# Masked attention: the value mixes of two key tiles issued in one run of eight

## The diff under test

In `pe_half` the mixes of the two key tiles, which stood after fill 2 and after fill 7, are issued back to back after fill 5. Scores 1 now follow fill 3, and scores 2 follow the mixes. Nothing else differs: the same instructions, buffers and semaphores.

```diff
             before = (Q, 0) if p == 1 else (Q - 1, 1)
             pe_fill(pe, Q, p, 0, 2)
             pe_scores(pe, Q, p, 0)
-            pe_fill(pe, Q, p, 2, 3)
+            pe_fill(pe, Q, p, 2, 4)
+            pe_scores(pe, Q, p, 1)
+            pe_fill(pe, Q, p, 4, 6)
             if before[0] >= 0:
-                pe_mix(pe, *before, 0)
-            pe_fill(pe, Q, p, 3, 5)
-            pe_scores(pe, Q, p, 1)
-            pe_fill(pe, Q, p, 5, 6)
+                for kc in range(2):
+                    pe_mix(pe, *before, kc)
             pe_scores(pe, Q, p, 2)
             pe_fill(pe, Q, p, 6, 8)
-            if before[0] >= 0:
-                pe_mix(pe, *before, 1)
             pe_scores(pe, Q, p, 3)
```

## What the kernel has to compute

```python
# per batch entry b and head h; q, k, v are 512 x 16 slices of the projected rows
s = q @ k.T                                  # 512 x 512 scores
s = where(mask == 0, very_negative, s)       # masked keys
p = softmax(0.25 * s, axis=-1)
o = p @ v                                    # the value mix
x = x + concat_heads(o) @ Wo + bo
```

## The kernel as it stood

| what | value |
|---|---|
| time, median of 3 (range) | 2202.05 us (2200.43 to 2205.87) |
| the profiled execution: its time, its span | 2202.38 us, 2200.7 us |
| mean granted TensorE clock | 0.864 |
| stretch 1290 to 1310 us: TensorE / VectorE / ScalarE busy | 18.80 / 16.86 / 12.41 us of 20 |
| maxima, VectorE L852 | 256 of 680 ns, 157.2 us busy |
| fills, TensorE L721 | 256 of 422 ns |
| scores, TensorE L768 | 256 of 390 ns |
| exponentials, ScalarE L827 | 128 of 1023 ns |
| value mixes, TensorE L783 | 512 of 599 ns, 67.3 us busy |

### Profiler output for the unedited kernel

One profiled execution on the slowest core, in us unless ns is written; L12 is line 12 of the kernel. 1 busy time (PEld: TensorE's weight loads), 2 busy tenths in 40 slices (PEclk: granted clock), 3 DMA queues, 4 the chain that ended last, 5 costly groups with the idle time before them and its releaser, 6 DMA issues. The chain is left out here.

```text
span 2200.7 us, 24034 instructions
## 1 busy us (share of the span) xinstructions
PE 1642.5 (75%) x7935; PEld 1001.0 (45%) x7940; DVE 1130.2 (51%) x1995; ACT 681.2 (31%) x1162; POOL 329.8 (15%) x386
## 2 busy tenths in 40 slices
PE   4778726977889439999763799974999673059997
PEld 3677613763223225666541222234555453036665
DVE  3899766458998351111552788845122365730111
ACT  2000024032777272222232266643222221012221
POOL 2000021023000015311420100000000340013332
PEclk7989867987989759999986699997999895569999
DMA  4000010000000431111225522001000215004441
GB/s 137 0 0 0 0 41 0 13 10 1 1 1 1 165 119 45 45 44 39 72 97 195 110 59 59 1 23 31 0 0 0 81 39 143 30 20 115 114 115 19
DMA packets 109042, 109.34 MB, mean 50 GB/s; under 512 B 35393, under 2 KB 90497, under 8 KB 108705
## 3 DMA queue, kind: packets, MB, share of 16 engines
q1 hardware_dynamic: 99184, 90.37, 13.8%
q0 software_dynamic: 9776, 17.93, 3.8%
HBM read 79.67 MB, written 28.31 MB: 49 GB/s over the span
## 5 line engine op out<-in xcount | busy, mean ns | idle before, releaser
L827 ACT ACTIVATE m_PT<-m_pst 128x1024 f32<-128x1024 f32 x128 | 127.8, 1023 | 121.7 <-PE m_pst L768 121.7
L852 DVE TENSOR_REDUCE m_m<-m_ring 128x1 f32<-128x512 f32 x256 | 157.2, 680 | 15.2 <-PE m_ring L721 13.0
L1123 DVE TENSOR_REDUCE r_mx<-r_ring 128x2 f32<-128x1024 f32 x128 | 151.6, 1217 | 11.4 <-PE r_ring L1001 8.9
L1099 ACT ACTIVATE r_PT<-r_pst 128x512 f32<-128x512 f32 x256 | 136.1, 607 | 66.2 <-PE r_pst L1047 66.1
L721 PE MATMUL m_ring<-m_KA,m_QA 97*128 97x512 bf16 x256 | 95.4, 422 | 53.7 <-DMA m_QA<-m_ones 43.9
L3104 DVE TENSOR_TENSOR ee_y<-ee_py,e_b 128x256 f32<-128x256 f32 x32 | 13.6, 424 | 218.0 <-PE ee_py L3046 218.0
L2243 DVE TENSOR_TENSOR ce_av<-ce_gl,ce_pu 128x512 f32<-128x512 f32 x40 | 27.5, 687 | 181.8 <-ACT ce_gl L2211 181.8
L3036 PE MATMUL ee_ps<-ee_xgT,e_W 128*128 128x512 f32 x256 | 113.3, 601 | 0.9 <-ACT ee_xgT L3074 0.9
L3046 PE MATMUL ee_py<-e_W,ee_hid 128*128 128x256 f32 x512 | 112.6, 381 | 1.2 <-ACT ee_hid L3082 0.8
L3046 PEld LDWEIGHTS ee_py<-e_W,ee_hid 128*128 128x128 f32 x512 | 96.6, 190 | 16.4 <-issue 1.8
L541 PE MATMUL h_pU<-ident,h_prod 128*128 128x128 f32 x512 | 75.8, 320 | 30.2 <-DVE h_prod L492 30.2
(11 more groups left out here) (668 smaller groups left out, 3276.9 us busy)
## 6 DMA issues: line engine op xcount, KB each, us to landing
e_W<-in_L_ffn_W_dram SPq DMA_DIRECT2D x16, 1024.0 KB, 10.0
m_q_rows<-m_pieces SPq DMA_DIRECT2D x24, 256.0 KB
m_k_rows<-m_pieces SPq DMA_DIRECT2D x24, 256.0 KB
m_QA<-m_q_rows SPq DMA_DIRECT2D x16, 384.0 KB
m_KA<-m_k_rows SPq DMA_DIRECT2D x16, 384.0 KB
c_results_by_slot<-ce_ys SPq DMA_DIRECT2D x40, 128.0 KB, 1.7
c_Wg<-in_L_ffn_Wg_dram SPq DMA_DIRECT2D x1, 4096.0 KB, 15.0
c_Wu<-in_L_ffn_Wu_dram SPq DMA_DIRECT2D x1, 4096.0 KB, 25.1
```

The source lines that it names most:

```text
L827: act.activation(PT[:, p, j, :, :].rearrange("p a s -> p (a s)"), pst[:, n % 2, :], ACT.Exp, scale=0.25).then_inc(exp_done, 1)
L852: v.tensor_reduce(m[:, Q % 2, n % 4, n // 4:n // 4 + 1], bank(at), AX.X, ALU.max).then_inc(ring_free, 1)
L1099: act.activation(PT[:, kc, j, :], pst[:, n % 3, :], ACT.Exp, scale=0.25).then_inc(exp_done, 1)
L1123: v.tensor_reduce(mx[:, Q % 2, qt, 2 * pair:2 * pair + 2], ring[:, at % 2, :, :], AX.X, ALU.max).then_inc(place_free, 1)
```

## Expected

VectorE was taken as the limit. Thirteen halves losing 1.0 us and fourteen losing 1.1 us make 28.4 us; added to 2202.05 us this gave 2230 us, range 2217 to 2239.

## Measured

Slower: a run takes 2.0% more time than it did.

The kernel with the change takes 2247.18 us (2241.58 to 2248.82), the kernel before 2201.49 us in the same comparison: a ratio of 1.0199, 95% interval 1.0177 to 1.0222. The change makes the kernel 45.7 us slower. The forecast had the sign and the place, but 28.4 us instead of 45.7, and its range ended at 2239.

What follows compares the result with a forecast made beforehand.

Steps and rivals of the forecast that it cites:

- TensorE's clock was put at nothing: In the stage of the change: every TensorE duration taken as before, no term for a falling clock, so 0 us.
- VectorE is the limit, and one start of a mix less buys nothing: Each half: VectorE sets the pace with 0.61 us maxima; joining saves TensorE 0.1 to 0.2 us, which alone buys nothing.
- The ring runs dry after fill 5: From fill 5 to readable fill 6: TensorE needs 2.9 us, VectorE has 1.83 us of maxima, so idles about 1.1 us.
- In a first half the turned output comes 1.0 us later: First half: output waits on scores behind the long run, ending some 7.0 us after the first maximum instead of 5.98.
- The last two groups cost nothing: Last four halves: only six lighter fills, all ahead of the run of mixes, so their loss was put at 0.
- The rival that TensorE is the limit and the joined runs give 5 to 6 us back: Whole stage: ring never dry, 32 joined runs return 0.15 to 0.2 us each, time 2196 us; chance of faster 0.04.
- The rival that a run of eight is slow in itself, or lowers the clock: Rival from a follow-up, not the main prediction: with runs of four, time returns to about 2202 us; no chance given.

## Looking back

### Why the prediction was wrong

**The main cause.** The change puts TensorE's work of a half where it can't be hidden. In a half TensorE computes eight blocks of scores (the fills 0 to 7), and VectorE takes the maximum of each; VectorE sets the pace, and a ring of three banks keeps TensorE from running ahead of it. Early in a half TensorE therefore stands idle (0.68 us ahead of fill 2 and 0.39 ahead of fill 3, in the first half from 1350.9 us of the changed kernel), and late in the half it has both mixes, two scores and two fills to do. A group of four heads takes 16.16 us instead of 13.79 at the full clock: 2.37 us x 12 groups are 28.4 of the 42.3 us that the stage grew. With the second mix alone put back after the last fill, the group still took 15.19 us, so 1.40 of the 2.37 us come with the first mix behind fill 5 (together with smaller moves of scores, which were not taken apart); joining the second mix to it brings the other 0.97.

**The step that failed: TensorE's clock was put at nothing.** The forecast took every duration of TensorE at the full clock and had no term for a fall. Before, TensorE was busy 139.1 of the 150 us from 1290 to 1440 and its granted clock was 1.00 throughout. With the change it was busy 122.0 us, and in four of the twelve groups the clock fell to 0.50 (1.2 GHz), twice for 6.8 us and twice for 3.4. Each fall came after TensorE had waited 0.73 and 0.68 us in a row, the long ones at the start of a third wait of 0.39 us, the short ones some 1.5 us behind it. Since TensorE is what VectorE waits for in that stretch, it shows in the time: the four groups were longer by 8.8 us. Without these 8.8 us the change would have cost 36.9 us, an estimate from the two figures, and the time would have been 2238 us, inside the range. When the scores of two heads in each half were issued twice, filling idle time and changing no result, no group was longer, the stage was 9.3 us shorter, and the kernel took 2232.31 us (ratio 1.0155, against 1.0199). The Trainium skill, "TensorE: Matmul & The Clock Gate", section "Part 1: The HAM clock gate (the "warmup" mystery)", says of this gate that "the default state is throttled, and activity releases the throttle"; the run with added work agrees, with a clock of 1.00 where the change had 0.94.

**The rest of the difference.** Beside the 28.4 us of the forecast, the profiled span grew by 8.8 us for the clock, 3.1 because a lost group was mis-sized, 1.9 in the last four halves and 3.0 outside the stage: 45.2 of 45.3 us.

**VectorE is the limit, and one start of a mix less buys nothing: right.** The saving exists: with the scores of the third head between the mixes it was 2.82 us from fill 5 to fill 6, joined 2.61 us, 0.21 us a half. The run itself took 1.85 us, as forecast. The Trainium skill, "TensorEngine Tiling (Array Packing)", section "Tiling Modes", says that a change of the tiling mode drains TensorE. The trace agrees in direction: one run of four holds the engine 0.98 us and starts 0.32 us after the fill ahead of it, where two fills start 0.22 us apart.

**The ring runs dry after fill 5: right, and mis-sized.** The forecast had 2.9 us from fill 5 to a readable fill 6 against 1.83 us of maxima, 1.1 us of waiting. Measured were 3.03 us (1354.69 to 1357.72) against 1.74 us (to 1356.43), so 1.29 us. The missing tenth in the first is the slow start of the run. A second half became 1.29 us longer (8.47 against 7.18).

**In a first half the turned output comes 1.0 us later: right.** It was 1.08 us (7.69 us for the half against 6.61). Putting ScalarE's copy ahead of the third exponential took 0.88 us off the group, which shows that chain. Both halves together: 2.37 us measured, 2.1 forecast. Of the 13.5 groups that the forecast counted, twelve gave 28.4 us, the last half with eight maxima 1.3, and the stretch before the first division 1.8: 31.5 instead of 28.4 us. That stretch also has a fall of the clock and, in both kernels, begins at the low clock, so its 1.8 us can't be split.

**The last two groups cost nothing: wrong.** The forecast put their four halves at 0, since all their six fills stand ahead of the run of mixes. They took 1.9 us more. In their first halves the turned output hangs on the same chain as in the others: TensorE waited 1.25 us for ScalarE's copy before it could turn the output, 0.42 us before the change.

**The rival that TensorE is the limit and the joined runs give 5 to 6 us back: fell.** It counted 32 joined runs where the change joins 31, which matters for 0.2 us of it; the time went the other way.

**The rival that a run of eight is slow in itself, or lowers the clock: fell.** With two runs of four and scores between them the kernel took 2240.05 us, and six groups were longer by a fall of the clock. Its counterpart, that a joined run costs nothing if it comes early, fell as well: joined after fill 2 the group took 15.11 us and the kernel 2222.92.

**Open.** Why the clock falls in one group and not in the next, which has the same order of work and the same waits. What the earlier scores of the second head cost or save by themselves. And 3.0 us of the difference between the two profiled spans lie outside the stage; where the stage begins varied by several us among runs of the same code.

### What to carry to other kernels

Where one engine feeds a slower one through a short ring, look at what the feeder has to do after each refill, not at its total: its idle time early in the round can't be carried over the ring, and what is moved late is paid for in large part (here 1.40 us a group with the first mix, 2.0 us of work, moved late). Spread the long runs that feed nothing (here the mixes) between the refills, the first as early as its inputs allow, and count what else starts behind them (here an exponential and a copy). If a change adds waiting to TensorE, read its granted clock in the stage as well: here the falls added 8.8 us to the 33.5 that the stage lost otherwise.

### What the runs showed of the hardware

More work made the kernel faster: 0.88 us of repeated score matmuls in each half, in idle time, took the ratio from 1.0199 to 1.0155, and the granted clock of TensorE stayed at 1.00 from 1250 to 1510 us (0.94 without the added work). No single wait of TensorE in the groups where the clock fell was longer than 0.81 us.

TensorE's share of busy time alone does not sort the kernels. With the second mix alone put back it was busy 132.3 of the 150 us from 1290 to 1440, and the clock fell in four of the twelve groups; with both mixes joined after fill 2 it was busy 127.1 us, and the clock fell in none of the twelve, only right behind them.

Joining two runs of four column-tiled float32 mixes saved 0.21 us of TensorE (2.61 against 2.82 us between the same two fills).
